# The scan's round reordered: the product of the rows first in sweeps 2 to 4, flag and maximum taken sooner, the next block's constants summed in the first banks, the old part once

## The edit

- The next block's constants are no longer summed in ps_a, copied to Apart and brought back by products with the identity. The shift's part, the mask and the older block's part are summed in the banks of sweep 0 (na0, nb0) directly, after sweep 5 and no longer among the sweeps; sweep 0 then adds Eold[1]'s part there.
- The sum with Eold[1]'s part in it is kept as Asb, now in two buffers, and copied right after sweep 0. Sweep 1 adds this sum, so Eold[1]'s product is not made a second time. In sweep 1 the weights' product comes ahead of the constants.
- In sweeps 2 to 4 the b product is issued ahead of the a product; before it was the other way round. The work for the next block stands one sweep later.
- TensorE makes the flag's sum before the scores of Eold[1], and loads the flag before sweep 0 of the next block. VectorE and ScalarE load it before their part of that sweep.
- The maximum of the next window's scores is taken before the end of the round; at the start of a round only the semaphore for GpSimd is raised.

```diff
 
-            def prep_zero(nb):
+            def next_zero(nb):
                 pe.wait_ge(zrow_ready, nb)
                 pe.wait_ge(e0_ready, nb)
                 hold(pe, "pe", zexp_ready, nb)
-                a = ps_a[:, AG:AG + AB].rearrange("p (b i) -> p b i", b=B)
+                a = ps_na0[:, 0:AB].rearrange("p (b i) -> p b i", b=B)
                 every_zero = zrow[W:AUG, W:GX + 1].unsqueeze(1).to_broadcast([B, B, G1])
                 mm(a, zexp[W:AUG, :], every_zero, stop=False)
                 mm(a[:, :, 0:S], ident, const("mask_in").rearrange("p (b i) -> p b i", b=B), start=False, stop=False)
 
-            def prep_const_a(nb, slot):
+            def next_old0_b(nb, slot):
                 pe.wait_ge(r0_ready, nb)
-                a = ps_a[:, AG:AG + AB].rearrange("p (b i) -> p b i", b=B)
-                mm(a, Eold[0][:], every(R[slot][:, W:GX + 1]), start=False)
-                mm(ps_a[:, AB:ALEN], zexp[W:AUG, :], zrow[W:AUG, :], stop=False)
-
-            def prep_const_b(slot):
-                mm(ps_a[:, AB:ALEN], Eold[0][:], R[slot][:], start=False).then_inc(const_psum, 1)
+                mm(ps_nb0[:, 0:GX + 1], zexp[W:AUG, :], zrow[W:AUG, :], stop=False)
+                mm(ps_nb0[:, 0:GX + 1], Eold[0][:], R[slot][:], start=False, stop=False)
+
+            def next_old0_a(slot):
+                mm(ps_na0[:, 0:AB].rearrange("p (b i) -> p b i", b=B), Eold[0][:], every(R[slot][:, W:GX + 1]),
+                   start=False, stop=False)
 
             def load_flag(c):
                 hold(pe, "pe", flag_ready, c)
@@ -668,13 +667,8 @@
 
             def old1_scores(nb, q, c):
 
-                pe.wait_ge(apart_ready, nb)
                 hold(pe, "pe", ct_ready, c)
                 key_scores(AUG, q, 1 - q, ps_old, ps_old1n, old1_psum, old1n_psum)
-
-            def first_const():
-                const_a(0, Apart)
-                const_b(0, Apart)
 
             def turn_coefs(p, t):
                 hold(pe, "pe", x_done, t)
@@ -692,96 +686,92 @@
                 c = checks(pe, n, extra)
                 t0 = pe.snap(extra) + (n - 2) * LATER
                 te = pe.snap(extra) + (n - 2) * LATER_E
-                slot = 1 - p
-                const_a(1, Apart)
-                const_b(1, Apart)
-                weigh_a(1, Eold[1][:], R[slot], False, False)
-                weigh_b(1, Eold[1][:], R[slot], False, False)
-                for k in range(1, FIXED):
-                    if k == 1:
-                        pe.wait_ge(x_first, c)
-                        pe.wait_ge(e_first, c)
-                        weigh_a(1, Efirst[:], Xfirst)
-                        weigh_b(1, Efirst[:], Xfirst)
-                        pe.wait_ge(a_kept, nb)
-                        pe.wait_ge(b_kept, nb)
-                    else:
-                        pe.wait_ge(x_done, t0 + k)
-                        pe.wait_ge(e_done, te + k)
-                        if k < FULL:
-                            weigh_a(k, Ein[(k + 1) % 2][:], X[(k + 1) % 2])
-                        weigh_b(k, Ein[(k + 1) % 2][:], X[(k + 1) % 2])
-                    if k + 1 < FIXED:
-                        if k + 1 < FULL:
-                            const_a(k + 1, Asb)
-                        const_b(k + 1, Asb)
-                    if k == 1 and prep:
+                pe.wait_ge(x_first, c)
+                pe.wait_ge(e_first, c)
+                weigh_a(1, Efirst[:], Xfirst, True, False)
+                pe.wait_ge(a_kept, c)
+                mm(ps_na1[:, 0:AB], ident, Asb[p][:, AG:AG + AB], start=False).then_inc(a_psum, 1)
+                weigh_b(1, Efirst[:], Xfirst, True, False)
+                pe.wait_ge(b_kept, c)
+                mm(ps_nb1[:, 0:GX + 1], ident, Asb[p][:, AB:ALEN], start=False).then_inc(b_psum, 1)
+                for k in range(2, FIXED):
+                    const_b(k, Asb[p])
+                    if k < FULL:
+                        const_a(k, Asb[p])
+                    if k == 3 and prep:
                         prep_shift(n)
-                    if k == 2 and prep:
+                    if k == 4 and prep:
                         prep_old0(n, 1 - p, 1 - p)
-                    if k == 3 and prep:
-                        prep_zero(n)
-                    if k == 4:
-                        if prep:
-                            prep_const_a(n, 1 - p)
-                        if row(n, 4):
-                            logits(n - 4)
-                    if k == 5:
-                        if prep:
-                            prep_const_b(1 - p)
-                        hold(pe, "pe", th_done, n - 1)
-                        values(n - 1, 1 - p, 0)
+                    if k == 5 and row(n, 4):
+                        logits(n - 4)
+                    pe.wait_ge(x_done, t0 + k)
+                    pe.wait_ge(e_done, te + k)
+                    weigh_b(k, Ein[(k + 1) % 2][:], X[(k + 1) % 2])
+                    if k < FULL:
+                        weigh_a(k, Ein[(k + 1) % 2][:], X[(k + 1) % 2])
 
             def next_start(n, p, prep, c):
 
+                flag_sum(c)
                 if prep:
-                    pe.wait_ge(apart_ready, n)
-                    first_const()
                     old1_scores(n, 1 - p, c + 1)
-                flag_sum(c)
+                else:
+                    hold(pe, "pe", ct_ready, c + 1)
                 if scanned(n + 2):
                     prep_window(n + 1, p)
+                load_flag(c)
+                if prep:
+                    first_sweep(p, c + 1)
 
             def scan_block(n, p):
 
                 prep = scanned(n + 1)
                 sweeps(n, p, prep)
                 c = checks(pe, n, extra)
+                if prep:
+                    next_zero(n)
+                    next_old0_b(n, 1 - p)
                 turn_coefs(p, pe.snap(extra) + (n - 1) * LATER + 1)
+                if prep:
+                    next_old0_a(1 - p)
+                hold(pe, "pe", th_done, n - 1)
+                values(n - 1, 1 - p, 0)
+                pe.reg_mov(left, PAIRS)
+                if row(n, 4):
+                    pe.wait_ge(lg_kept, n - 2)
+                next_start(n, p, prep, c)
+                values(n - 1, 1 - p, 1)
                 if row(n, 3):
                     turn_rows(n - 3)
-                next_start(n, p, prep, c)
-                values(n - 1, 1 - p, 1)
-                if prep:
-                    first_sweep(p, c + 1)
-                pe.reg_mov(left, PAIRS)
-                load_flag(c)
                 with pe.While(lambda: pe.snap(more) >= 1):
...
                 act.copy(R[slot][:, W:GX], ps_old0n).then_inc(r0_ready, 1)
 
-            def prep_const(nb):
-                act.wait_ge(const_psum, nb)
-                act.copy(Apart[:], ps_const).then_inc(apart_ready, 1)
-
             def old1_weights(c):
                 act.wait_ge(old1_psum, c)
                 act.activation(Eold[1][:], ps_old, ACT.Exp).then_inc(e1_ready, 1)
@@ -975,11 +960,12 @@
                                ps_na[k % 2][:, 0:AB].rearrange("p (b i) -> p b i", b=B)[:, :, 0:S], ACT.Exp, scale=rz
                                ).then_inc(e_done, 1)
 
-            def first_weights(c):
+            def first_weights(c, slot):
                 act.wait_ge(first_recip, c)
                 act.activation(Efirst[:].rearrange("p (b i) -> p b i", b=B),
                                ps_na0[:, 0:AB].rearrange("p (b i) -> p b i", b=B)[:, :, 0:S], ACT.Exp, scale=rz_first
                                ).then_inc(e_first, 1)
+                act.copy(Asb[slot][:, AG:AG + AB], ps_na0[:, 0:AB]).then_inc(a_kept, 1)
 
             def load_flag(c):
                 hold(act, "act", flag_ready, c)
@@ -988,8 +974,6 @@
             def scan_block(n, p):
                 prep = scanned(n + 1)
                 t0 = act.snap(extra) + (n - 2) * LATER
-                act.wait_ge(first_recip, checks(act, n, extra))
-                act.copy(Asb[:, AG:AG + AB], ps_na0[:, 0:AB]).then_inc(a_kept, 1)
                 if row(n, 4):
                     rows_out(n - 4)
                 for k in range(1, FULL):
@@ -1006,12 +990,12 @@
                             logits_out(n - 4)
                         if row(n, 3):
                             norm_x1(n - 3)
+                act.reg_mov(left, PAIRS)
                 if prep:
-                    prep_const(n)
                     old1_weights(checks(act, n, extra) + 1)
-                    first_weights(checks(act, n, extra) + 1)
-                act.reg_mov(left, PAIRS)
                 load_flag(checks(act, n, extra))
+                if prep:
+                    first_weights(checks(act, n, extra) + 1, 1 - p)
                 with act.While(lambda: act.snap(more) >= 1):
...
                 v.wait_ge(old1n_psum, c)
                 v.tensor_copy(R[slot][:, W:GX], ps_old1n).then_inc(r1_ready, 1)
 
-            def first_rows(c):
+            def first_rows(c, slot):
                 v.wait_ge(first_a, c)
```

(62 more changed lines are left out.)

## What the kernel has to compute

```python
q_local = feature @ wq_w + wq_b
init_buf = feature[:, :W, :]                      # W = 64
def step(buf, q_i):
    ki = jnp.concatenate([buf, jnp.zeros((B, 1, D), feature.dtype)], axis=1)
    scores = jnp.einsum('bwd,d->bw', q_i[:, None, :] * ki, w2_w) + w2_b[0]
    alpha = jax.nn.softmax(scores, axis=1)
    v_i = jnp.einsum('bwd,bw->bd', ki, alpha)
    new_buf = jnp.concatenate([buf[:, 1:, :], v_i[:, None, :]], axis=1)
    return (new_buf, v_i)
_, vs = jax.lax.scan(step, init_buf, qs)
```

## Baseline

| | us |
|---|---|
| median of 3 runs | 2096.05 (2094.24 to 2101.6) |
| the profiled execution | 2101.76 |
| its span in the trace | 2099.9 |
| PE busy | 1636.2 (78%) |
| DVE busy | 1053.4 (50%) |
| POOL busy | 738.4 (35%) |
| ACT busy | 647.4 (31%) |

### One profiled run, no edit

How to read it: one execution, slowest core, us unless ns; L and a number is a source line. 1 busy time by engine, 2 the same in 40 slices (tenths; PEclk the granted TensorE clock), 3 DMA queues, 4 the chain that set the end, 5 groups by cost and what they waited for, 6 DMA issues and landing times.

```text
span 2099.9 us, 39879 instructions
## 1 busy us (share of the span) xinstructions
PE 1636.2 (78%) x11971; PEld 1366.3 (65%) x11971; DVE 1053.4 (50%) x3167; ACT 647.4 (31%) x1571; POOL 738.4 (35%) x1170
## 2 busy tenths in 40 slices
PE   5589888888888888887397999999999999990000
PEld 4477777777777777775256878787878888880000
DVE  2233444444444444444694554545455445545665
ACT  2422233333333333333003443444443434430000
POOL 1122344444444444445005231313223231106876
PEclk9876999999999899998598999999999999995555
DMA  5410000000000000000001121221212121106444
GB/s 133 126 37 1 10 10 10 10 10 10 10 10 10 10 10 10 10 10 11 10 2 48 46 86 43 80 70 61 82 41 81 51 91 41 41 21 190 124 133 123
DMA packets 81657, 100.40 MB, mean 48 GB/s; under 512 B 16985, under 2 KB 71074, under 8 KB 81442
## 3 DMA queue, kind: packets, MB, share of 16 engines
q1 hardware_dynamic: 69282, 65.75, 10.0%
q0 software_dynamic: 12288, 33.57, 5.5%
HBM read 65.74 MB, written 33.56 MB: 47 GB/s over the span
## 4 chain that ended last, share of the span: by engine, by line
PE 65%; issue 13%; POOL 10%; DVE 7%; ACT 2%; DVEq 2%; DMA 1%; ACTq 0%; POOLq 0%; SPq 0%
PE bank L510 62%; POOL wbuf L488 5%; ACT h_high L1072 1%; DVE h_low L1408 1%; POOL shift_b L407 1%; POOL Dn L409 1%; PE bank L579 1%; PE bank L681 1%; DVEq L1193 1%; POOL col L405 1%; DVE w_low L1396 1%; PE bank L860 1%; ACT arena L922 1%; DVE col L1198 1%; DVE Asb L1210 1%
## 5 line engine op out<-in xcount | busy, mean ns | idle before, releaser
L510 PE MATMUL bank<-w_both,h_high 128*128 128x512 f32 x1024 | 371.4, 404 | 26.2 <-DVE h_low L1408 14.0
L1077 ACT ACTIVATE arena<-bank,b1T 128x512 f32<-128x512 f32 x256 | 176.6, 690 | 547.1 <-PE bank L510 547.1
L463 POOL DMA_INDIRECT stage<-x_rows,slot_token x128 | 138.2, 1080 | 516.7 <-PE bank L860 386.2
L1408 DVE TENSOR_TENSOR h_low<-arena,h_high 128x512 fp32r<-128x512 f32 x256 | 198.0, 785 | 233.9 <-ACT h_high L1072 233.7
L510 PE MATMUL bank<-w_both,h_low 128*128 128x256 f32 x1024 | 290.1, 283 | 0.0
L510 PEld LDWEIGHTS bank<-w_both,h_high 128*128 128x128 f32 x1024 | 195.7, 191 | 76.1 <-DVE h_low L1408 19.1
L510 PE MATMUL bank<-dT_high,w_high 128*128 128x512 f32 x512 | 200.6, 392 | 5.6 <-POOL w_both L456 3.4
L510 PE MATMUL bank<-dT_high,w_low 128*128 128x512 f32 x512 | 200.6, 392 | 0.0
L510 PE MATMUL bank<-dT_low,w_high 128*128 128x512 f32 x512 | 200.3, 391 | 0.0
L510 PEld LDWEIGHTS bank<-w_both,h_low 128*128 128x128 f32 x1024 | 197.2, 193 | 0.0
L974 ACT ACTIVATE Ein<-bank,col 128x128 f32<-128x128 f32 x260 | 95.7, 368 | 301.4 <-DVE col L1158 297.4
(11 more groups left out here) (178 smaller groups left out, 2996.3 us busy)
## 6 DMA issues: line engine op xcount, KB each, us to landing
wbuf<-in_L_ffn_w SPq DMA_DIRECT2D x16, 1024.0 KB, 8.0
expert_out<-orow SPq DMA_DIRECT2D x32, 512.0 KB, 2.9
stage<-in_L_attn_feature SPq DMA_DIRECT2D x64, 128.0 KB, 2.5
x_rows<-xs SPq DMA_DIRECT2D x16, 512.0 KB
out<-stage SPq DMA_DIRECT2D x64, 128.0 KB, 2.6
xs<-x_rows SPq DMA_DIRECT2D x8, 512.0 KB, 8.2
stage<-x_rows,slot_token POOLq DMA_INDIRECT x128, 2.8
wbuf<-expert_out,slot_get POOLq DMA_INDIRECT x128, 2.9
```

The lines of the kernel that those rows point to most:

```text
L463: pool.indirect_dma_start(stage[j % 2][:, t, :], None, x1d, bass.IndirectOffsetOnAxis(ap=slot_token[:, n:n + 1], axis=0), bounds_check=NT ...
L510: return pe.matmul(o, l, r, start=start, stop=stop, **kw)
L1077: act.activation(h_raw[:, m, :], ps_h[m % len(ps_h)][:], ACT.Relu, bias=b1T[:, bass.ds(e, 1), m:m + 1].rearrange("p o m -> p (o m)")).then ...
L1408: v.tensor_tensor(h_low[:, m, :], h_raw[:, m, :], h_high[:, m, :].bitcast(F32), ALU.subtract).then_inc(h_ready, 1)
```

## Timing with the edit

The kernel now needs 2.3% more time.

The changed kernel takes 2143.87 us (median of four, 2137.14 to 2152.6) against 2095.14 us for the kernel before (median of four, 2091.48 to 2101.6): a ratio of 1.0232, 95% interval 1.0186 to 1.0277. It is slower by 49 us, where 2000 us was forecast; whether by more than 2% the interval leaves open.

What follows compares the result with a forecast made beforehand. It took TensorE as nearest to a limit in the scan's rounds, though it also waits. Sweeps at 7.0 us and 0.1 us less tail gave 1.6 us per round, about 98 us over 62 rounds: 2000 us, range 1965 to 2050.

Steps and rivals of the forecast that it cites:

- What the round would gain: One scan round of 32 steps, 13.5 us before: 1.6 us less per round over 62 rounds, about 98 us.
- the sweeps: Scan round, first product to fifth reciprocal: from 8.6 us to 7.0 us, not shrinking by all the work removed.
- the tail: Scan round after the fifth sweep: 0.1 us less, though some of the next block's constants lengthen it.
- The waits: TensorE's idle time in a scan round: 0.76 us for flag and loop, about 1.0 us for GpSimd's step row.
- The wait of TensorE for the step row that GpSimd makes: After the maximum in each scan round, about 1.0 us: should almost vanish, the row being wanted one sweep later.
- the idle time of 0.76 us per round for flag and loop: Between scan rounds: loading the flag before the first sweep puts most of it beside exponential and row copy.
- GpSimd's last result of the layer norm (z): End of GpSimd's chain in a round: third sweep's statistics need it 0.5 us after writing, limiting the sweeps' gain.
- The way it was said to end slower: Scan: rows' product adds 0.2 us per sweep, constants lengthen the tail, z stops VectorE; about 2115 us, chance slower 0.08.

## Afterwards

### Why the prediction was wrong

**The cause of the measured outcome is TensorE's clock.** The changed kernel took 2143.87 us. With four products per round added that nobody reads, two ahead of the fifth sweep's product and two ahead of the flag's sum, it took 2070.96 us, with the granted clock from 300 to 1000 us at 0.95 instead of 0.77. With the same four products put at sweeps 2 and 3 it took 2148.35 us at a clock of 0.82. If waits or a longer chain had set the time, more work would not have mended it. The unread results went into another bank in the second of these two kernels, so the place is not quite their only difference.

- **What the round would gain: about right, at the full clock, with luck in its terms.** The prediction split a round in two: the sweeps, from the first product with sweep 0's weights to the fifth sweep's reciprocal, and the tail, from there to the next such product. It took 1.6 us off a round, the sweeps going from 8.6 to 7.0 us and the tail losing 0.1 us; these two add up to 1.7 us. The round of 13.5 us that it started from is the longer kind of two that alternate in the kernel before (12.9 and 13.5 us); its 49 rounds at the full clock between 300 and 1000 us average 13.13 us. In a round of the changed kernel at the full clock the sweeps take 6.87 us (first product at 615.28, fifth reciprocal at 622.15) and the tail 4.67 us, where it was 4.93 us. That round is 11.54 us, 1.6 us below the average.
- **The waits: right.** The wait of TensorE for the step row that GpSimd makes, 54.4 us in 53 waits between 200 and 1000 us, is gone, and so is the idle time of 0.76 us per round for flag and loop. GpSimd's last result of the layer norm (z) now comes last ahead of the statistics that read it, as was said, but VectorE waited only 0.19 us for it in that round.
- **The step that failed: that rows of before, all taken at a clock of 1.00, would hold for the new order.** The sum priced every product as it ran before. The change moved the next block's constants, products of four rows among them, behind the fifth sweep, beside the products of 64, 32 and one column. It also took products of the whole array out of the turn of the round: those with Apart, and the turning of the rows, which it put at the end of the tail. TensorE then fell to 1.2 GHz 48 times between 300 and 1000 us, against twice before; 37 of these falls came within 1.3 us after the turning of the coefficients began. The mean round was 13.84 us. The 2.3 us above 11.54 us, over 62 rounds, make 143 us, and 2144 less 143 is 2001 us: an estimate of what the change would take if the clock never fell in the scan. That it lies beside the 2000 us forecast is in part luck, as the kernel before did not hold the clock from 100 to 300 us either (0.82, after the change 0.70), and the forecast did not count on gaining that.
- **The way it was said to end slower was another one.** The prediction had the product of the rows, put first, lengthen each sweep by 0.2 us, for 2115 us. With that order alone undone the kernel took 2132.48 us, 11 us less than the changed kernel and still 38 us above the kernel before.
- **A thought that fell on the way:** that the six removed products had by themselves held the clock where they stood. With six unread products at their places, two ahead of the flag's sum and four at the start of the round, the kernel took 2287.94 us at a clock of 0.77. One product ahead of the fifth sweep's product and one ahead of the flag's sum raised the clock to 0.84 and left 2132.96 us, two and two made it 0.95 and 2070.96 us. As two ahead of the flag's sum, with four at the start of the round, did not raise the clock, the two ahead of the fifth sweep's product seem to be needed; neither place was filled alone.
- **What stays open.** That the small products are what lets the clock fall is argued from the rows around the falls and from where whole-array products helped. No run put the constants or the turning of the rows back where they had been, so how much each move did is not known.

The Trainium skill, "TensorE: Matmul & The Clock Gate", section "Part 1: The HAM clock gate (the "warmup" mystery)", names two levels, 1.2 and 2.4 GHz, that follow how busy the engine has been. The trace agrees on the levels: the windows inside a stretch read 0.50 or 1.00. On the same page of the Trainium skill the section "HAM oscillation — how this bites in real kernels" lays falls that come back in every pass of a loop to waits in which TensorE idles. The pattern of nearly one fall per pass is the one seen here, but the waits are not: TensorE was busy 97% of 300 to 1000 us by the profile and its longest wait was 0.7 us, and the kernel with four added products waited more (26.9 against 13.0 us between 300 and 950 us) at a clock of 0.98 instead of 0.77. Here the measurement decides: the clock fell on an engine that showed hardly any idle time. The ends of matmuls are modelled in the profile, so gaps inside its records are not excluded.

### What to carry to other kernels

Before pricing a change to a TensorE loop by durations from its trace, look at the granted clock they were taken at and ask what the change does to the kind of products, not only to their number: here small products were gathered and whole-array ones taken away, and the clock halved in nearly every round while the busy share went up. After a change, read the clock line ahead of the waits; two equal rounds of one trace, here 13.91 and 11.54 us, price the clock at once. To test it, add unread whole-array products in front of the fall and the same number elsewhere, and enough of them: one at each place left the question open, two at each gave 77 us between the two placings.

### What the runs showed of the hardware that was not expected

- After the change TensorE, at a busy share of 1.00 in each microsecond from 597 to 600 us, fell from 2.4 to 1.2 GHz. The kernel before kept a clock of 0.98 from 300 to 1000 us with a busy share of 84%.
- Added work made a kernel faster: four unread products per round took 73 us off 2143.87 us and brought it 1.1% below the kernel before, although they lengthen a round at the full clock from 11.54 to 12.48 us.
- Added work at another place was charged at the low rate and did not raise the mean clock: six added products cost 2.3 us per round, and the clock stayed at 0.77. Four of them took 0.44 us each in a stretch at the low rate.
